# Scores and u of key blocks 2 and 3 as one product each, with z and Wvo side by side

### What does this kernel compute?

```python
# per batch element; w = 4 blocks of W = 128 tokens
x = x + attn(layernorm(x)); x = x + ffn(layernorm(x))
def attn(x):
    q, k, v = split(x @ w_attn.T); q = q / W
    sim = where(keep, q_block_i @ [k_block_i-1, k_block_i].T, 0)
    return (square(relu(sim)) @ [v_block_i-1, v_block_i]) @ w_o.T
def ffn(x):   # w1, w2: 704 x 256, w3: 256 x 704, quantised to -1, 0, 1
    return quant_matmul(sigmoid(quant_matmul(x, w1)) * quant_matmul(x, w2), w3)
```

### Which lines change?

z and Wvo now lie side by side in one tile of 768 columns per half (`zw_hi`, `zw_lo`). For the two key blocks 2 and 3 the product x z (scores) and the product x Wvo (u) share their stationary operand, and become one product over adjacent columns: 512 columns for block 2 and 384 for block 3 (there the scores of one query block instead of two). Both land in `a_bank[1]`; u and the scores of blocks 0 and 1 stay apart, in `a_bank[0]`. This holds for the steps of elements 2 to 7. ScalarE and VectorE take u and the scores of blocks 2 and 3 out in pieces of their own, and VectorE's order of work within a step changes with it. Further parts: Wv is loaded by SyncE's queue, ahead of w1, instead of ScalarE's; in the join of the first step and step 2, z's low parts and high parts come ahead of other work, and GpSimd's weight copies are reordered; in the last element the down products of tokens 2 and 3 end one after the other, block 3 in a bank of its own, and each is added and stored by itself.

```diff
-        wvo_hi, wvo_lo = sb("wvo_hi", [P, KD, D], F32R), sb("wvo_lo", [P, KD, D], F32R)
+        zw_hi, zw_lo = sb("zw_hi", [P, KD, T + D], F32R), sb("zw_lo", [P, KD, T + D], F32R)
+        z_hi, z_lo = zw_hi[:, :, 0:T], zw_lo[:, :, 0:T]
+        wvo_hi, wvo_lo = zw_hi[:, :, T:T + D], zw_lo[:, :, T:T + D]
...
-        z_hi, z_lo = sb("z_hi", [P, KD, T], F32R), sb("z_lo", [P, KD, T], F32R)
...
+            sp.wait_ge(x0_half_loaded, 16)
+            sp.dma_start(wat[:, 2 * KD:3 * KD, :], w_attn[2 * D:3 * D, :].rearrange("(c p) d -> p c d", p=P))\
+              .then_inc(wv_loaded, 16)
...
-            for h in range(2):
-                sp.wait_ge(out_ready, 2 * B - 1 + h)
-                sp.dma_start(out_dram[:, B - 1, 2 * h:2 * h + 2], xblk(B - 1, 2 * h, 2).rearrange("p (j d) -> p j d", j=2))\
+            for at, (j, n) in enumerate(((0, 2), (2, 1), (3, 1))):
+                sp.wait_ge(out_ready, 2 * B - 1 + at)
+                sp.dma_start(out_dram[:, B - 1, j:j + n], xblk(B - 1, j, n).rearrange("p (j d) -> p j d", j=n))\
                   .then_inc(stored, 16)
-            sp.wait_ge(stored, 16 * (B + 1))
+            sp.wait_ge(stored, 16 * (B + 2))
...
+            def u_first(b):
+                x_hi, x_lo = xT_of(b)
+                bk = a_take(b, UV, 0)
+                for j in (0, 1):
+                    js = slice(j * P, (j + 1) * P)
+                    last = three(bk[:, j * D:(j + 1) * D],
+                                 [(x_hi[:, k, js], x_lo[:, k, js], wvo_hi[:, k, :], wvo_lo[:, k, :]) for k in range(KD)])
+                last.then_inc(a_full, 1)
+            def scores_first(b):
+                x_hi, x_lo = xT_of(b)
+                bk = a_take(b, SC, 0, need=ZT)
+                for j in (0, 1):
+                    js, qs = slice(j * P, (j + 1) * P), slice(j * P, (j + 2) * P)
+                    last = three(bk[:, j * 2 * P:(j + 1) * 2 * P],
+                                 [(x_hi[:, k, js], x_lo[:, k, js], z_hi[:, k, qs], z_lo[:, k, qs]) for k in range(KD)])
+                last.then_inc(a_full, 1)
+            def scores_and_u(b, j):
+                x_hi, x_lo = xT_of(b)
+                bk = a_take(b, UV if j == 2 else SC, 1, need=ZT)
+                if j == 3:
+                    pe.wait_ge(u23_lo_ready, (b - 2) * 2 + 1)
+                js = slice(j * P, (j + 1) * P)
+                three(bk[:, (j - 2) * P:512], [(x_hi[:, k, js], x_lo[:, k, js], zw_hi[:, k, j * P:], zw_lo[:, k, j * P:])
+                                               for k in range(KD)]).then_inc(a_full, 1)
...
+                    if h == 1 and not (isinstance(b, int) and b < 2):
+                        pe.wait_ge(u23_lo_ready, (b - 1) * 2)
...
-                if isinstance(b, int) and b == 0 and n == 0:
-                    pe.wait_ge(w3_copied, 3)
+                if isinstance(b, int) and b == 0 and n in (0, HC - 1):
+                    pe.wait_ge(w3_copied, 2 if n == 0 else 3)
...
-                        last = pe.matmul(d_bank[j // 2][:, (j % 2) * D:(j % 2 + 1) * D], part[:, j * P:(j + 1) * P],
-                                         w[:, n, :], start=(n == 0 and j % 2 == 0 and q == 0),
+                        apart = isinstance(b, int) and b == B - 1 and j == 3
+                        home = a_bank[0][:, 0:D] if apart else d_bank[j // 2][:, (j % 2) * D:(j % 2 + 1) * D]
+                        last = pe.matmul(home, part[:, j * P:(j + 1) * P],
+                                         w[:, n, :], start=(n == 0 and q == 0 and (j % 2 == 0 or apart)),
                                          stop=(n == NU - 1 and q == len(parts) - 1), skip_group_check=True)
-                        if n == NU - 1 and j % 2 == 1:
+                        if n == NU - 1 and (j % 2 == 1 or len(tokens) == 1):
...
-                u_products(a)
+                u_first(a)
+                scores_and_u(a, 2)
                 down(g, 2)
                 down(g, 3)
-                scores(a)
+                scores_first(a)
+                scores_and_u(a, 3)
...
-            for tokens in ((0, 1), (2, 3)):
+            for tokens in ((0, 1), (2,), (3,)):
...
+            def u_high_behind_scores(b, j):
+                act.wait_ge(a_full, turn_of(b, UV if j == 2 else SC, B - 1) + 2)
+                act.activation(u_hi[:, j, :], a_bank[1][:, 2 * P:], ACT.Copy).then_inc(a_hi if j == 2 else u3_hi_ready, 1)
...
-            act.dma_start(wat[:, 2 * KD:3 * KD, :], w_attn[2 * D:3 * D, :].rearrange("(c p) d -> p c d", p=P))\
-               .then_inc(wv_loaded, 16)
...
-                hid_high(0, 4)
-            def step(a, ahead):
+            def step(a, ahead, first=False):
                 f, g = a - 1, a - 2
                 z_high(a)
-                u_high(a)
-                hid_high(g, 5)
+                if first:
+                    hid_high(0, 4)
+                else:
+                    hid_high(g, 5)
+                u_high(a, (0,))
+                u_high_behind_scores(a, 2)
+                if first:
+                    hid_high(g, 5)
                 tail_stack(g)
                 x2_high_landed(f)
+                u_high_behind_scores(a, 3)
                 squares(a, 0)
...
+            def u_low_behind_scores(b, j):
+                if j == 2:
+                    dve.wait_ge(a_hi, highs_of(b, UV, B - 1) + 2)
+                else:
+                    dve.wait_ge(u3_hi_ready, b - 1)
+                dve.tensor_tensor(u_lo[:, j, :], a_bank[1][:, 2 * P:], u_hi[:, j, :].bitcast(F32), ALU.subtract)\
+                   .then_inc(u23_lo_ready, 1)
+            def mask_block(b, j):
+                if j == 2:
+                    dve.wait_ge(at_hi_ready, b * 2)
+                src, dst = (slice(0, 2 * P), slice(2 * P, 4 * P)) if j == 2 else (slice(P, 2 * P), slice(P, 2 * P))
+                cap = cap23[:, 1:3, :] if j == 2 else cap23[:, 0:1, :]
+                dve.scalar_tensor_tensor(out=sc_pos[:, 1, dst], in0=a_bank[1][:, src], scalar=0.0,
+                                         in1=cap.rearrange("p a q -> p (a q)"), op0=ALU.max, op1=ALU.min).then_inc(a_drained, 1)
...
-            def norm1(b, deal=True):
-                normalise(b, mv1, rstd1, rstd1_ready, b + 2, xn1, xn1_ready, range(NB), deal)
+            def norm1(b, deal=True, blocks=range(NB)):
+                normalise(b, mv1, rstd1, rstd1_ready, b + 2, xn1, xn1_ready, blocks, deal)
...
                 hidden(0, 4)
-                turn2(1)
-                hidden(0, 5)
-            def step(a, ahead):
+            def step(a, ahead, first=False):
                 f, g = a - 1, a - 2
-                z_low(a)
+                if first:
+                    z_low(a, (0,))
+                    turn2(1)
+                    hidden(0, 5)
+                    z_low(a, (1,))
+                else:
+                    z_low(a)
                 if ahead:
                     stats_ahead(a + 1)
-                u_low(a)
+                u_low(a, (0,))
                 if ahead:
-                    norm1(a + 1)
+                    norm1(a + 1, True, (0, 1))
+                u_low_behind_scores(a, 2)
+                mask_block(a, 2)
                 x2_low_landed(f)
                 mask(a, 0)
-                mask(a, 1)
+                if ahead:
+                    norm1(a + 1, True, (2, 3))
+                u_low_behind_scores(a, 3)
+                mask_block(a, 3)
                 if ahead:
                     turn1(a + 1)
-                add_ffn(g, (0,))
+                add_ffn(g)
                 hidden(f, 0)
-                add_ffn(g, (1,))
                 hidden(f, 1)
                 add_half(a, 0)
                 half_stats(a, 0)
@@ -1019,20 +1093,20 @@
                 half_stats(a, 1)
                 if ahead:
                     x_low_landed(a + 1, 0)
+                hidden(f, 2)
                 half_moments(a, 1)
-                hidden(f, 2)
                 norm2(a, 0, ahead)
-                norm2(a, 1, ahead)
                 if ahead:
                     x_low_landed(a + 1, 1)
                 hidden(f, 3)
+                norm2(a, 1, ahead)
                 hidden(f, 4)
...
-            add_ffn(last)
+            add_ffn(last, (0,))
+            for j in (2, 3):
+                dve.wait_ge(d_full, last * 2 + j)
+                dve.scalar_tensor_tensor(out=xblk(last, j), in0=(d_bank[1] if j == 2 else a_bank[0])[:, 0:D], scalar=1.0 / FFN_UP,
+                                         in1=xblk(last, j), op0=ALU.mult, op1=ALU.add).then_inc(out_ready, 1)
...
-                copy_w12((0,))
                 hid_low(0, 1)
-                copy_w12((1,))
+                pool.wait_ge(prep_drained, N_FILLS - 1)
+                copy_w3(0, 2)
+                copy_w3(2, 4)
                 hid_low(0, 2)
                 inv_std2(1)
+                hid_low(0, 3)
                 pool.wait_ge(prep_drained, N_FILLS)
-                copy_w3(0, 2)
-                copy_w3(2, 4)
                 copy_w3(4, HC)
```

(14 more changed lines are left out.)

### What does the profiler show before the change?

The page is one execution under the profiler, slowest core; times in us unless marked ns, Lnnn a source line. Parts: engine busy times, 40 slices in busy tenths (PEclk is TensorE's granted clock), DMA queues, the critical chain, the costliest instruction groups (busy, mean ns, idle before and its releaser), DMA issues.

```text
span 236.3 us, 4592 instructions
## 1 busy us (share of the span) xinstructions
PE 228.4 (97%) x1506; PEld 187.0 (79%) x1506; DVE 182.9 (77%) x387; ACT 127.1 (54%) x226; POOL 122.3 (52%) x141
## 2 busy tenths in 40 slices
PE   7899999999899999999999999999999999999994
PEld 7789788887787699767987699758977798769573
DVE  3699997799897888798788879798789845674353
ACT  1675657654454744656544735655545745355470
POOL 2261874957626743477436742575436804465350
PEclk9999999999999999999999999999999999999999
DMA  6984341000306040321206040502114030200202
GB/s 214 332 267 154 115 130 49 1 3 1 89 0 178 3 89 3 85 92 21 68 6 171 0 89 0 144 34 57 32 38 140 3 89 0 91 3 0 89 3 89
DMA packets 17646, 17.55 MB, mean 74 GB/s; under 512 B 1120, under 2 KB 17376, under 8 KB 17632
## 3 DMA queue, kind: packets, MB, share of 16 engines
q1 hardware_dynamic: 16816, 16.58, 24.7%
q10 hardware_dynamic: 816, 0.79, 1.1%
HBM read 7.41 MB, written 4.19 MB: 49 GB/s over the span
## 4 chain that ended last, share of the span: by engine, by line
PE 77%; DVE 12%; DMA 4%; issue 2%; POOL 2%; ACT 1%; SPq 0%; DVEq 0%
PE up L421 30%; PE a_bank L337 29%; PE d_bank L444 17%; DMA xs<-in_L_attn_x_dram 4%; DVE xn L788 3%; DVE z_lo L794 1%; DVE stats L769 1%; DVE above L938 1%; DVE hid L898 1%; DVE below L938 1%; POOL at_lo L1084 1%; POOL hid_lo L1077 1%; DVE turned L802 1%; DVE u_lo L794 1%; DVE sc_pos L863 0%
## 5 line engine op out<-in xcount | busy, mean ns | idle before, releaser
L1077 POOL TENSOR_TENSOR hid_lo<-hid,hid_hi 128x512 f16<-128x512 f32 x39 | 52.6, 1356 | 32.5 <-ACT hid_hi L641 32.3
L421 PE MATMUL up<-x2T_hi,w12T 128*128 128x512 f32 x176 | 54.1, 425 | 0.6 <-ACT w12T L655 0.6
L898 DVE TENSOR_TENSOR hid<-up,gate 128x512 f32<-128x512 f32 (+1 forms) x48 | 32.6, 679 | 22.8 <-ACT gate L631 16.9
L421 PE MATMUL up<-x2T_lo,w12T 128*128 128x512 f16 (+1 forms) x176 | 46.6, 383 | 0.0
L631 ACT ACTIVATE gate<-up 128x512 f32<-128x512 f32 x40 | 23.8, 596 | 34.2 <-PE up L421 34.2
L421 PEld LDWEIGHTS up<-x2T_hi,w12T 128*128 128x128 f32 x176 | 31.9, 189 | 8.5 <-ACT w12T L655 0.8
L788 DVE TENSOR_SCALAR xn<-xs,mv,rstd 128x256 f32<-128x256 f32 (+1 forms) x64 | 33.8, 626 | 2.3 <-POOL rstd L1062 1.9
L1084 POOL TENSOR_TENSOR at_lo<-sc_sq,at_hi 128x512 fp32r<-128x512 f32 (+1 forms) x16 | 18.9, 1200 | 30.0 <-ACT at_hi L623 29.9
L641 ACT ACTIVATE hid_hi<-hid 128x512 fp32r<-128x512 f32 x40 | 25.2, 629 | 13.6 <-DVE hid L898 12.6
L421 PEld LDWEIGHTS up<-x2T_lo,w12T 128*128 128x128 f16 (+1 forms) x176 | 15.8, 109 | 20.5 <-issue 11.3
L444 PE MATMUL d_bank<-w3T,hid_hi 128*128 128x256 f32 x160 | 27.8, 294 | 0.0
(11 more groups left out here) (135 smaller groups left out, 525.1 us busy)
## 6 DMA issues: line engine op xcount, KB each, us to landing
xs<-in_L_attn_x_dram SPq DMA_DIRECT2D x7, 512.0 KB, 3.7
out_dram<-xs SPq DMA_DIRECT2D x7, 512.0 KB, 3.0
w_n<-turned SPq DMA_DIRECT2D x24, 128.0 KB, 2.7
wat<-turned SPq DMA_DIRECT2D x20, 128.0 KB, 2.7
w_n<-in_L_ffn_w_dram SPq DMA_DIRECT2D x2, 640.0 KB, 6.2
w_n<-in_L_ffn_w_dram SPq DMA_DIRECT2D x1, 704.0 KB, 8.5
wat<-in_L_attn_w_attn_dram SPq DMA_DIRECT2D x1, 512.0 KB, 4.4
out_dram<-xs SPq DMA_DIRECT2D x2, 256.0 KB, 2.1
```

What stands on the lines that cost most here:

```text
L421: last = pe.matmul(up_bank[n % 2][g][:, :], w[:, k, c, :], part[:, k, :], start=(lows == 0 and k == 0), stop=(lows == 1 and k == KD - 1))
L898: dve.tensor_tensor(hid[rows, n % 2, :], up_bank[n % 2][1 if n < HC else 0][rows, :], gate[rows, n % 2, :], ALU.mult).then_inc(hid_ready, 1)
L1077: pool.tensor_tensor(o, i, h.bitcast(F32), ALU.subtract).then_inc(hid_lo_ready, 1)
```

### How long did it take before?

| | before |
|---|---|
| time, median of 3 runs | 238.7 us (238.33 to 238.99) |
| time of the profiled execution | 238.12 us |
| its span | 236.3 us |
| granted TensorE clock | 1.00 throughout |
| TensorE busy (matmuls) | 228.4 us, 97%, 1506 matmuls |
| VectorE busy | 182.9 us, 77% |
| ScalarE busy | 127.1 us, 54% |
| GpSimd busy | 122.3 us, 52% |
| TensorE in a middle step (106 to 132 us) | 26.00 of 26.00 us busy |
| VectorE in that step | 21.99 of 26.00 us busy |
| chain that ended last, by engine | PE 77%, DVE 12%, DMA 4%, issue 2%, POOL 2% |

### What was predicted before the run?

The prediction took TensorE, never idle in the repeated steps, to bound the kernel by its matmuls' cost. Terms 2.3 + 0.9 + 0.4 = 3.6 us took 238.7 to 235.1 us, range 233.8 to 237.0.

### What happened to the run time?

Run time went down by 1.4%.

The changed kernel takes 235.16 us (median of 6 runs, 234.82 to 235.48) against 238.52 us (238.05 to 239.06): 3.36 us less, a ratio of 0.9864 with a 95% interval of 0.9848 to 0.9879. The spans of the two profiled executions are 233.2 and 236.3 us, 3.1 us apart.

What follows compares the result with a forecast made beforehand.

Steps and rivals of the forecast that it cites:

- the matmuls of six steps: Steps of elements 2 to 7: scores and u fall from 5.68 to 5.29 us a step, 2.3 us over six steps.
- the join of step 2: TensorE's 1.3 us wait for z_lo: 0.9 us back, as the second z_lo may still be late by some tenths.
- the end: Last add (0.69 us) covers half the columns and its store half the bytes: 0.4 us less.
- 0.39 us a step: Scores and u, 48 matmuls of 256 columns at 5.68 us, become 24, 6 of 512 and 6 of 384: 5.29 us.
- The spare time on VectorE: Middle step: VectorE done with block 2's mask at 117.3, TensorE at block 3's product at 118.6, 1.3 us spare.
- the steps stay without gaps: Repeated steps: TensorE never idles, and the matmul saving holds if no new wait appears.
- the slower outcome: VectorE late to block 2's mask, TensorE waiting about 1 us beyond its gain in six steps: about 241 us; slower, chance 0.05.
- Wv's load: Moving this load counts as nothing, as VectorE there waits for the second x.

### Why was the prediction right, and where it was not?

The forecast was 235.1 us, 3.6 us less; the changed kernel took 235.16 against 238.52 us, 3.36 less (ratio 0.9864, 0.9848 to 0.9879), and 3.1 less in the spans of the profiles. The total was right, but one of its terms was not there. By terms I had forecast 2.3 us from the matmuls of six steps, 0.9 from the join of step 2 and 0.4 from the end; the profiles show 2.7, nothing and 0.4.

**The main cause is TensorE work in the steps.** TensorE has no gap in the steps of elements 3 to 7 (a step is one turn of the pipeline, with the attention of one batch element), before or after, so each step is as long as its matmuls. Scores and u took 48 matmuls of 256 columns in 5.72 us; they now take 24 of 256, 6 of 512 and 6 of 384 in 5.29 us, and a step fell from 26.04 to 25.58 us, 2.30 us over five steps and 0.40 more in step 2. With the joint products taken apart again, and everything else as changed, a step was 26.01 us and the kernel took 237.38 us. I had forecast 0.39 us a step; the chain shows 0.43 for these products and 0.46 for the step. The small error was to use 2.84 us for both groups of 24, where the second took 2.88.

**The saving needs both halves of the edit.** It is neither the number of matmuls nor the dropped columns alone. With block 3's joint product kept 512 columns wide, 12 matmuls fewer at the old columns, a step was 25.94 us (0.10 less than before) and the kernel took 237.18 us. With the unused 128 columns dropped but scores and u in products of their own, a step was 25.95 us (0.09 less) and the kernel took 237.26 us: matmuls of 128 columns started 0.112 us apart, those of 256 some 0.118. So something other than the columns sets a floor near 0.11 us. Matmuls of 128 columns on bfloat16 data start 0.055 us apart in the changed kernel, so it is not the issue of matmuls as such. Every matmul of these products has its own load of a float32 stationary operand in the profile, and I take this load for the floor: the stream of 128 columns is too short to cover it. No run left the loads out, so a slower stream of float32r data at 128 columns is not excluded. The Trainium skill, "TensorE: Matmul & The Clock Gate", section "LDWEIGHTS (loading the stationary operand)", puts a load in ns at the number of its columns over 1.2, which makes an estimate of 107 ns for 128 columns. The spacing of 112 ns is near that; the profile's records of these loads are longer, 0.19 us each, and overlap. In the joint product the 128 columns of the scores cost what their streaming costs: a matmul of 384 columns took 0.175 us, as I had interpolated, between 0.118 for 256 columns and 0.233 for 512.

**The join in step 2 gave nothing; this step of the prediction failed.** I had expected 0.9 us, since TensorE waited 1.3 us there for the low part of z, and z now comes ahead of a transpose and a gating product. The wait did go, but step 2 became only 0.40 us shorter, which is what the joint products save: with them taken apart and the new join kept, the stretch from the end of z of step 2 to z of step 3 took 24.99 us, as before the change (24.96), and not 24.56. TensorE then waited 0.24 us for the second z_lo and 0.83 us for the mask of block 2. That mask is queued on VectorE behind the normalisation of the next element, which stood 0.95 us until rstd came from GpSimd at 63.8 us, a time set by VectorE's statistics and not by TensorE. I had checked this path in a middle step, where rstd is there in time, and not in step 2. With the old order of z_lo put back, the rest as changed, the kernel took 235.29 us, and block 3's product started at 66.19 instead of 66.28 us, in an execution that ran 0.15 us ahead from the start. With the mask moved ahead of that normalisation the wait vanished from step 2, but in the profile most of the gain was gone by the end of block 3's product in step 3 (93.08 against 93.19 us), because VectorE was late with z_lo there. That profile is of the slowest of four executions; the kernel's 234.60 us (233.75 to 235.05) is not clearly below the changed kernel's.

**The spare time on VectorE was half of what I reckoned.** I had 1.3 us between the mask of block 2 and TensorE's arrival in a middle step; it was 0.63. I had halved the 2.54 us of four blocks of normalisation, but the first two took 1.83 us and the last two 0.88. The 2.54 us were uneven too: the first two blocks met a GpSimd operation that began at 116.57, as they began. The 0.63 us still sufficed, so the forecast that the steps stay without gaps held, by half the margin; this is how near the slower outcome was. The 241 us that I gave for that outcome are 235.1 and six waits of 1 us; waits of 1 us beyond the gain would have made some 243.

**The end came as forecast.** 0.4 us: TensorE's last product ended 3.28 us before the end of the span (233.02 of 236.30) and now 2.86 us (230.34 of 233.20). The last add went from 0.69 to 0.42 us and the rest, the last store, from 2.57 to 2.41 us. This is read from the two profiles; no run put the old end back, so the cause of this part is not shown.

**Wv's load I had counted as nothing, and the two profiles agree with that,** as VectorE's statistics of the second x start at 11.80 and 11.88 us and z of step 2 ends at 56.85 us in both. But with the load put back on ScalarE's queue the changed kernel took 236.14 us (235.38 to 237.13, ratio 0.9910), beside 235.29 us for a kernel on the same chip that kept the new load and differed from the changed one only in the order of z_lo. In the profile of its slowest execution Wv landed 6.4 us after its issue and TensorE waited 1.80 us for it, where before the change the same load landed in 5.6 us and the wait of 0.88 us was covered. So the move is worth something in some executions. That may be what the medians fell beyond the spans (3.36 against 3.1 us), but the profiled execution of the kernel before was also a short one, 238.12 us against a median of 238.52. Why the kernel before, with the same queue, shows no such spread (237.92 to 238.49 us on that chip) stays open. So the closeness of 235.1 to 235.16 us owes something to luck: 0.9 us that were not there, against 0.4 more from the steps, 0.2 because I counted from 238.7 where the median came to 238.52, and perhaps some tenths from Wv's load.

### What carries over to other kernels?

Where two products share a stationary operand and one of them is narrower than 256 columns (128 here), lay their moving operands side by side: the narrow one then costs only its columns (384 columns in 0.175 us here, against 0.112 + 0.118 us for 128 and 256 apart). Two of 256 columns gain next to nothing by it (0.233 us for 512, against 0.118 + 0.118). Before counting a wait as gained, follow the next operation that the waiting engine needs in that same stage, and not in a typical one: here the mask behind a stalled normalisation took the whole of 0.9 us. And price half of a group by where it falls in time, not by half of the group's sum.

### What did the runs show of the hardware?

The normalisation (float32, SBUF to SBUF, two blocks) took 0.86 to 0.88 us when GpSimd was idle or in a short operation, 1.83 us when its start met one GpSimd tensor_tensor of 1.28 us, and 2.88 us beside two of them in a row (2.65 us). GpSimd's timeline in the middle step of the changed kernel:

```profile
114.45 1.28 POOL L1155 TENSOR_TENSOR tail_st<-hid,tail_hi 64x512 fp32r<-64x512 f32 x1
```

It lies over the first two blocks (114.52) and not over the last two (118.64). The excess is 0.95 us where 1.21 us of the GpSimd operation lie over the normalisation, and 2.0 us where 2.59 us do. The GpSimd operations kept their length (1.28 us, and 2.65 for two), so it looks as if VectorE had waited rather than both being slowed. The Trainium skill, "SBUF — State Buffer", section "SBUF: two separate sides", says that VectorE in a two-port mode and GpSimd share a port pair under an exclusive lock, and that the one that comes second waits for the whole of the other's instruction. That VectorE was held up while GpSimd, which had begun 0.06 to 0.07 us earlier, was not agrees with this. The rows do not show which mode the normalisation ran in, the excess is less than the whole overlap, and no run here took the GpSimd operation away.
